# A graph network kernel: two of the four edge-major one-hots of a table round made by VectorE

**Profiler page.** How to read it: one execution, slowest core, us unless ns; L and a number is a source line. 1 busy time by engine, 2 the same in 40 slices (tenths; PEclk the granted TensorE clock), 3 DMA queues, 4 the chain that set the end, 5 groups by cost and what they waited for, 6 DMA issues and landing times. The chain is left out here.

```text
span 5143.1 us, 80447 instructions
## 1 busy us (share of the span) xinstructions
PE 3631.0 (71%) x22704; PEld 2390.6 (46%) x22705; DVE 2975.2 (58%) x4931; ACT 1551.2 (30%) x3116; POOL 1860.5 (36%) x1920
## 2 busy tenths in 40 slices
PE   6996115888888588777666658677666866666796
PEld 5664114555555344444444445454445444444343
DVE  7777976777778623456555546655555655554202
ACT  0110001456610122244344425344443534333000
POOL 4777881000000000000777720177770047774000
PEclk9999987999999799889787789877878978777898
DMA  2000001455555498569444429844444954443684
GB/s 57 3 3 3 2 10 38 118 144 155 160 181 179 145 320 287 199 251 381 131 123 127 125 38 358 316 123 126 125 120 147 380 201 125 126 127 72 234 263 153
DMA packets 374630, 793.97 MB, mean 154 GB/s; under 512 B 57810, under 2 KB 224560, under 8 KB 359473
## 3 DMA queue, kind: packets, MB, share of 16 engines
q1 hardware_dynamic: 279281, 585.75, 33.1%
q0 software_dynamic: 72704, 164.92, 13.1%
q10 hardware_dynamic: 22464, 40.90, 2.1%
HBM read 501.27 MB, written 289.67 MB: 154 GB/s over the span
## 5 line engine op out<-in xcount | busy, mean ns | idle before, releaser
L1253 PE MATMUL ps<-ring,onehot 128*128 128x260 f32 x2496 | 1060.7, 554 | 528.1 <-DVEq L1276 523.7
L694 POOL DMA_INDIRECT ring<-relation_rows,index x1248 | 1248.4, 1000 | 387.9 <-issue 337.1
L1859 DVE TENSOR_TENSOR agg<-agg,ps 128x260 f32 x1248 | 530.9, 425 | 571.5 <-PE ps L1253 411.3
L676 POOL COPY index<-rel_row 128x8 uint32 (+1 forms) x159 | 32.0, 201 | 2248.6 <-DMA relation_rows<-ring 1651.3
L1253 PEld LDWEIGHTS ps<-ring,onehot 128*128 128x128 f32 x2496 | 502.7, 248 | 554.9 <-issue 542.5
L647 POOL DMA_INDIRECT records<-put_rec,index x400 | 548.4, 1371 | 152.6 <-issue 107.7
L868 ACT ACTIVATE onehot<-lane,minus_local 128x128 f32<-128x128 f32 x1248 | 381.5, 388 | 673.1 <-DVEq L1276 672.7
L1229 PEld LDWEIGHTS ps<-er_top,member 128*128 128x128 bf16 x3744 | 337.8, 113 | 351.1 <-issue 196.9
L1109 PE MATMUL ps<-ring,hT 128*128 128x512 f32 (+1 forms) x1010 | 426.8, 573 | 76.0 <-DVEq L1276 76.0
L1060 PE MATMUL ps<-ring,onehot 128*128 128x256 f32 x1392 | 348.4, 396 | 74.8 <-issue 39.6
L1229 PE MATMUL ps<-er_top,member 128*128 x3744 | 310.5, 175 | 50.9 <-DVEq L1276 46.5
(11 more groups left out here) (356 smaller groups left out, 5361.1 us busy)
## 6 DMA issues: line engine op xcount, KB each, us to landing
relation_rows<-ring SPq DMA_DIRECT2D x78, 2048.0 KB, 7.8
adjacency<-agg SPq DMA_DIRECT2D x600, 128.0 KB, 1.9
ring<-adjacency SPq DMA_DIRECT2D x90, 832.0 KB, 4.7
ring<-adjacency SPq DMA_DIRECT2D x90, 768.0 KB, 4.9
member<-source_d SPq DMA_DIRECT2D x156, 256.0 KB, 3.7
onehot<-scatter_d SPq DMA_DIRECT2D x39, 1024.0 KB, 9.3
member<-member_d SPq DMA_DIRECT2D x156, 256.0 KB
agg<-adjacency SPq DMA_DIRECT2D x35, 832.0 KB, 4.9
```

The source lines that it names most:

```text
L694: nc.gpsimd.indirect_dma_start(out=ring[j][:, g, 0:width], out_offset=None, in_=table, in_offset=bass.IndirectOffsetOnAxis(ap=index[j][:, ...
L1253: nc.tensor.matmul(slot_ps, onehot[k][:, g, :], ring[j][:, g, :], start=True, stop=True).then_inc(z_sum, 1)
L1859: v.tensor_tensor(at, at, msg_ps[g % MSG_SLOTS], ALU.add).then_inc(z_added, 1)
```

**Starting point.**

| | before |
|---|---|
| time, median of three runs | 5138.78 us |
| profiled execution, its time | 5144.98 us |
| its span on the core | 5143.1 us |
| TensorE matmul busy | 3631.0 us (71%) |
| VectorE busy | 2975.2 us (58%) |
| ScalarE busy | 1551.2 us (30%) |
| loads of edge-major one-hots | 39 of 1024 KB, 9.3 us each to landing |
| stores of relation rows | 78 of 2048 KB, 7.8 us each to landing |
| loads of source one-hots | 156 of 256 KB, 3.7 us each to landing |

**Reference program.**

```python
ht = jnp.einsum('nd,rdo->nro', h, W_rel[l])          # 16 relations
h_rel = jax.ops.segment_sum(ht[src, etype], dst, num_segments=n) + h @ W_loop[l] + b_rel[l]
z = (h @ W_gat[l]).reshape(n, H, DH)                 # 4 heads of 32
el = jnp.sum(z * attn_l[l], axis=-1)
er = jnp.sum(z * attn_r[l], axis=-1)
e = jax.nn.leaky_relu(el[src] + er[dst], 0.2)
m = jax.ops.segment_max(e, dst, num_segments=n)      # needs the maximum of el[src] per destination
ex = jnp.exp(e - m[dst])
alpha = ex / jax.ops.segment_sum(ex, dst, num_segments=n)[dst]
h_gat = jax.ops.segment_sum(alpha[:, :, None] * z[src], dst, num_segments=n)
```

**Change tried.** VectorE makes the edge-major one-hots of the first two groups of a round by comparing the local destination of each edge with the column number, between the sum of the first group's scores and the products of the second group. SyncE loads those of the other two groups, 0.5 MB instead of 1 MB a round. TensorE waits for VectorE's pair ahead of the first group's spread and for the loaded pair ahead of the third's. The local destinations are kept in a tile of their own, as their old place is overwritten in the first table stage.

```diff
+        sorted_local = sb("sorted_local", [P, TILES])
...
-        scatter_in = sem("scatter_in")
+        scatter_in, scatter_ready = sem("scatter_in"), sem("scatter_ready")
...
                     def load_hots(r):
-                        sp.dma_start(scatter_hots, scatter_d[:, bass.ds(r * (RING * G * P), RING * G * P)]).then_inc(scatter_in, 16)
+                        sp.dma_start(scatter_hots[:, 2 * G * P:4 * G * P],
+                                     scatter_d[:, bass.ds(r * (RING * G * P) + 2 * G * P, 2 * G * P)]).then_inc(scatter_in, 16)
...
                         if q == 0:
                             pe.wait_ge(tops_split, n)
+                            pe.wait_ge(scatter_ready, n * 2)
+                        if q == 2:
                             pe.wait_ge(scatter_in, n * 16)
...
             def sort_done():
+                v.tensor_copy(sorted_local[:, :], sorted_fields[:, :, 3])
...
+                def scatter_onehot(r, q):
+                    cols = bass.ds((r * RING + q) * G, G)
+                    link(v.tensor_tensor(scatter_hot[q], spread(sorted_local[:, cols], P), across(lane[:, :], G), ALU.is_equal))
+                    tell(scatter_ready)
...
                         sum_scores(j)
+                        if j == 0 and not first:
+                            scatter_onehot(i - 1, 0)
+                            scatter_onehot(i - 1, 1)
                         if j == 1 and not first:
                             split_best(n)
...
-                for i in steps.rounds(dve_, ROUNDS - 1, 18):
+                for i in steps.rounds(dve_, ROUNDS - 1, 20):
                     table_round(i + 1, False)
                 n = before_m + ROUNDS
                 best_of_tiles(ROUNDS - 1, n)
+                scatter_onehot(ROUNDS - 1, 0)
+                scatter_onehot(ROUNDS - 1, 1)
                 split_best(n)
```

**After the run.** Change in run time: +2.6%.

The kernel with the change takes 5276.6 us (median of four runs, 5272.4 to 5285.3) against 5140.4 us before: a ratio of 1.0264, 95% interval 1.0244 to 1.0284, or 136 us more. The forecast was 5229 us, 5200 to 5252 us.

What follows compares the result with a forecast made beforehand. The prediction took VectorE's path, not transfers, to bound the table rounds. 39 rounds times 2.4 us gave 94 us, plus a copy below 1 us, less 4 us, on 5140.4 us: 5229 us, range 5200 to 5252 us.

Steps and rivals of the forecast that it cites:

- What bounds the stage: In the table stages' 39 rounds of 16.60 us, VectorE's path sets the time; TensorE waits 0.32 us for its split.
- The rival, 1.3 us a round gained from 0.5 MB less: If transfers set the table rounds, 8% comes off, 1.3 us in each of 39, giving 5087 us; chance of faster 0.03.
- The price of the one-hots on VectorE's path: Between sum and next product: 2.45 us for two one-hots, 0.25 and 0.4 of gaps, less 0.64 absorbed: 2.46 us a round.
- the forecast's sum of 90 us: Over the table stages: 39 rounds times 2.4 us, 94 us, with 4 us taken off.
- VectorE's last wait of the round moves along unchanged: VectorE's wait for the fourth group's scores follows TensorE work behind split and spread, so it shifts and absorbs nothing.
- The 4 us taken off: Over the table stages, 4 us taken back by less crowded transfers in 19 us rounds or roomier first or last rounds.

**Why the prediction was right in direction and too small.**

The main cause of the outcome is VectorE's longer path in 36 of the 39 rounds of the table stages, 2.4 to 2.7 us a round, and on top of it a fall of TensorE's clock in every one of these, 1.6 to 1.7 us a round in the mean, which the forecast left out. The three others, each the last of its stage, lost 0.4 to 0.6 us.

**What bounds the stage: right for 36 of 39 rounds.** The forecast read a round of 16.6 us with the DMA engines busy 0.95 of it as bound by VectorE, since TensorE still waited 0.32 us for VectorE after the last transfer it needed. With half of the one-hot load taken away and the same one-hots read twice in its place, an ordinary round took 16.6 us as before, and the kernel 5144.4 us, 0.9996 of the time before. With VectorE's work added and the load left whole it took 5281.3 us, as slow as the change. The rival, 1.3 us a round gained from 0.5 MB less, is excluded by both. In the last round of a stage, where no scores run beside, the load did come last: TensorE had waited 3.7 to 3.8 us for it.

**The price of the one-hots on VectorE's path: right.** The forecast had 1.226 us each, some gaps, less the 0.64 us that VectorE waited there: 2.46 us a round. The time from the sum's end to the next product went from 0.64 to 3.24 us, 2.60 us more. With TensorE kept busy in its wait by products of constants, rounds in which the clock stayed full took 18.8, 19.0 and 19.2 us in the three stages, 2.5, 2.4 and 2.7 us above those of before. In the trace of that kernel the 36 rounds are 89.2 us longer and the three last ones together 1.5 us, and the forecast's sum of 90 us meets that. By the medians that kernel took 75 us more than before; outside these rounds its trace is 12.8 us shorter, 8.2 us of it ahead of the twelve rounds of the first stage, and the cause of that stays open.

**That VectorE's last wait of the round moves along unchanged: the step that failed.** The forecast said that VectorE's wait for the scores of the fourth group ends with TensorE work behind the spread, "so it moves along and absorbs nothing", and put it at nothing in the sum. It took TensorE's work between the split and VectorE's last product of the round as a fixed length that only starts later. It did start later, and it got longer. The wait of TensorE at the spread went from 0.3 to 4.0 us, and the four relation products behind it from 1.96 us to between 3.2 and 3.8 us, in the round looked at 3.6 us at a granted clock of 0.54, where it had been 1.00. VectorE waits for what follows them, so its own wait grew from 1.32 to 3.01 us. The forecast had taken the clock of 1.00 of the round before for granted, while it belonged to a TensorE whose waits were 3.2 us a round in pieces of at most 1.2 us; with the change they were 5.5 us in the round looked at, 3.95 us of it in one piece. With 64 products of constants put in the wait, which add 2.88 us of work to TensorE and nothing to the result, the products took 1.96 us again, the clock was 1.00 over the whole of the first two stages, and the kernel took 5222.3 us, ratio 1.0153 against 1.0264. The difference is 57 us of the 136 us by the ratios, and 56.7 us in the 36 rounds of the traces. That is what the clock cost, less what it still cost in four rounds of the third stage, where it fell all the same. So the time without most of the falls lies within the 5200 to 5252 us that was forecast for the change itself.

The Trainium skill says, in "TensorE: Matmul & The Clock Gate", section "Part 1: The HAM clock gate", that the reduced clock is the default state and that activity releases it, and in the section "HAM oscillation — how this bites in real kernels" that a wait before each block of work can make every block start at the reduced clock. The traces agree in the main: with the change all 36 rounds measured had the slow products, and added work, not less, brought the full clock back in the same place. But the work behind the wait did not always start slow: in 26 of the 36 rounds the clock fell only after it had begun, up to 1.0 us later.

**The 4 us taken off, for lighter transfers or for a first or last round with more room: half right.** The last rounds had the room: their two one-hots cost 0.4 to 0.6 us instead of 2.5 us, some 6 us less in three stages, as TensorE's wait for the load of one-hots absorbed them. The first of the twelve rounds had none and became 3.3 to 3.9 us longer. Lighter transfers gave nothing in any of the 36: a round's transfers went from 15.8 to 15.2 us, and no round got shorter for it. The rest of the kernel came out some microseconds shorter in the profiled executions, for which no cause was looked for; four executions of the kernel before lie between 5136 and 5151 us.

What stays open is when exactly the clock falls. Two rounds in a row with a wait at the spread of 1.56 us each, in the kernel with half the load, and two with 2.10 and 2.12 us, in the one with a single one-hot made, differed in it. Beside the first round of each stage, the clock fell in 2 of 33 rounds before (0.0 to 0.5 us at the spread), in 10 of 33 with half the load (0.6 to 1.6 us), in 20 of 33 with one one-hot made (1.0 to 2.2 us) and in all with the change (3.5 to 4.3 us). Within one kernel the length of the wait does not decide it: with one one-hot made it fell in all 11 rounds of the first stage behind waits of 1.0 to 1.9 us, and in 9 of 22 of the two others behind waits of 1.2 to 2.2 us. Nor does TensorE's waiting of a whole round: before and with half the load it adds up to about the same, 2.7 to 3.4 us, while the longest piece of it went from 1.1 to 1.4 us in nearly all rounds to as much as 1.56 us.

**What to carry to other kernels.**

A stage whose DMA engines are busy 0.95 of the time need not be bound by them: here another wait ended later, half a megabyte taken off a round was worth nothing, and 2.5 us put on VectorE's path cost all of themselves. Look at the last round of a loop by itself, though: here it waited for the load, and the same 2.5 us cost 0.4 to 0.6 us. A busy share also falls when the round gets longer; multiply it by the round before comparing. When a change makes TensorE wait some microseconds in each round, price the matmuls behind the wait at the half clock too, from rows of the same trace where they ran so: here that was 1.6 to 1.7 us on top of 2.5 us. If such a wait can't be taken away, a little harmless TensorE work in it can be faster than none.

**What the runs showed of the hardware.**

The fall of the clock can come after the wait and not in it, and it is short: in one round the trace shows 1.00 during the 3.8 us in which TensorE did nothing, 0.54 in the 3.7 us of work that followed, and 1.00 again in the next group, 1.4 us after those. In 26 of the 36 rounds it fell so, up to 1.0 us behind the end of the wait; in the ten others within the wait, 0.1 to 1.9 us before its end. In five rounds it stayed down longer, and these took 21.1 to 22.5 us. Four relation products took 1.96 us at the full clock and up to 3.76 us at the half.

A fall needs no single long wait: with at most 1.56 us at the spread, 1.22 us before the turn of the maxima and 0.56 us before that of the scores, it came in ten rounds out of 33 with half the load. And 64 bf16 products of 96 columns, 2.88 us, kept the clock full in 32 of 36 rounds, where each had lost it without them.
